# A tree layer with attention behind it: order of the trees, and where its queries are transposed

**Trace summary.** The page is one execution under the profiler, slowest core; times in us unless marked ns, Lnnn a source line. Parts: engine busy times, 40 slices in busy tenths (PEclk is TensorE's granted clock), DMA queues, the critical chain, the costliest instruction groups (busy, mean ns, idle before and its releaser), DMA issues.

```text
span 1887.6 us, 23521 instructions
## 1 busy us (share of the span) xinstructions
PE 1497.2 (79%) x8319; PEld 815.9 (43%) x8319; DVE 1179.4 (62%) x2202; ACT 877.5 (46%) x1309; POOL 279.3 (15%) x346
## 2 busy tenths in 40 slices
PE   1699999998538873991798999999958873878898
PEld 1243333332423463881344333333433462666566
DVE  7398889994866550104588899989355563444233
ACT  1317777778123620220323777777534521655222
POOL 3001111000001003005320100000001005524200
PEclk7799999999867976996879999999987976989999
DMA  4731466300037132531470222320078146876100
GB/s 157 172 108 19 93 149 153 73 1 2 1 83 141 20 112 80 174 116 54 101 196 1 35 35 35 40 30 2 1 157 179 19 121 205 268 222 202 47 14 23
DMA packets 126980, 171.91 MB, mean 91 GB/s; under 512 B 22903, under 2 KB 92523, under 8 KB 126736
## 3 DMA queue, kind: packets, MB, share of 16 engines
q1 hardware_dynamic: 111440, 138.60, 31.4%
q0 software_dynamic: 15424, 31.80, 5.3%
HBM read 100.73 MB, written 69.29 MB: 90 GB/s over the span
## 4 chain that ended last, share of the span: by engine, by line
PE 52%; DVE 24%; issue 8%; DMA 7%; ACT 4%; POOL 2%; SPq 2%; POOLq 0%; ACTq 0%; DVEq 0%
PE ps L627 13%; DVE arena L1153 13%; PE ps L574 10%; PE ps L649 4%; PE ps L749 3%; PE ps L760 3%; PE ps L844 3%; PE ps L865 3%; PE ps L795 2%; PE ps L586 2%; ACT arena L974 2%; PE ps L803 2%; PE ps L494 1%; DMA arena<-leaf_in 1%; DVE x L1283 1%
## 5 line engine op out<-in xcount | busy, mean ns | idle before, releaser
L1153 DVE TENSOR_REDUCE arena<-ps 128x2 f32<-128x1024 f32 (+2 forms) x800 | 675.5, 887 | 118.3 <-PE ps L574 63.1
L974 ACT ACTIVATE arena<-ps 128x1024 f32<-128x1024 f32 (+1 forms) x576 | 559.1, 1023 | 278.8 <-PE ps L649 276.6
L574 PE MATMUL ps<-k_stack,q_stack 48*128 48x512 f32 x1024 | 312.2, 484 | 69.2 <-DVE arena L1153 41.9
L627 PE MATMUL ps<-arena 128*32 128x512 f32 x2304 | 312.9, 615 | 4.0 <-ACT norm L966 2.5
L574 PEld LDWEIGHTS ps<-k_stack,q_stack 48*128 48x128 f32 x1024 | 126.6, 187 | 366.8 <-DVE arena L1153 313.5
L649 PE MATMUL ps<-q_stack,k_stack 50*128 50x512 f32 x1024 | 251.6, 431 | 5.1 <-DVE arena L1240 2.2
L1580 POOL DMA_DIRECT2D q_stack<-arena x128 | 66.0, 522 | 725.5 <-DVEq L1182 702.2
L649 PEld LDWEIGHTS ps<-q_stack,k_stack 50*128 50x128 f32 x1024 | 126.8, 187 | 49.1 <-ACT arena L974 31.5
L494 PE MATMUL ps<-ident,norm 128*128 128x128 f32 x192 | 43.9, 396 | 109.4 <-DVE norm L1093 108.8
L627 PEld LDWEIGHTS ps<-arena 128*32 128x32 f32 x2304 | 46.0, 108 | 91.8 <-issue 67.4
L494 PEld LDWEIGHTS ps<-ident,norm 128*128 128x128 f32 x192 | 34.6, 216 | 116.6 <-issue 108.9
(11 more groups left out here) (225 smaller groups left out, 1988.6 us busy)
## 6 DMA issues: line engine op xcount, KB each, us to landing
arena<-in_moe_w SPq DMA_DIRECT2D x16, 1024.0 KB, 8.0
q_stack<-q_parts SPq DMA_DIRECT2D x192, 64.0 KB, 5.5
k_stack<-k_parts SPq DMA_DIRECT2D x96, 128.0 KB, 6.2
leaf_in<-arena POOLq DMA_DIRECT2D x3, 4096.0 KB, 17.0
arena<-q_parts SPq DMA_DIRECT2D x96, 128.0 KB, 5.1
arena<-leaf_in SPq DMA_DIRECT2D x45, 256.0 KB, 3.6
leaf_out<-arena SPq DMA_DIRECT2D x45, 256.0 KB, 2.8
q_parts<-arena SPq DMA_DIRECT2D x16, 512.0 KB, 8.8
```

The source lines that it names most:

```text
L574: mm = pe.matmul(ps[:, bank + c - first, :], queries(a, gi, j, False, qc * CH + qt * P, P), keys(a, gi, j, False, kc * CH, CH), start=True ...
L627: mm = pe.matmul(ps[32 * j:32 * j + 32, 4, :], va[:, t, h * VW:h * VW + 32], probs[n % 2][:, j, :], start=(kt == 0), stop=(kt == a.ktiles ...
L974: act.activation(probs[n % 2][0:a.krows, 2 * pr:2 * pr + 2, :], ps[0:a.krows, 2 * pr:2 * pr + 2, :], ACT.Exp, scale=scale)\
L1153: dve.tensor_reduce(dst, src, AX.X, ALU.max).then_inc(s["mfree"], 1)
```

**Starting point.**

- median of 3 runs: 1893.03 us (1892.84 to 1899.62)
- profiled execution, its own time: 1889.37 us
- profiled execution, span: 1887.6 us
- mean granted TensorE clock: 0.897
- TensorE busy: 1497.2 us, 79%
- VectorE busy: 1179.4 us, 62%
- ScalarE busy: 877.5 us, 46%
- GpSimd busy: 279.3 us, 15%
- first leaf block to last eviction of one: about 1595 to 1739 us
- closing attention: about 1739 us to the end

**Task.**

```python
def _fff(x, node_w, node_b, w1, b1, w2, b2):
    cur = jnp.zeros((N,), jnp.int32)
    for _ in range(DEPTH):                       # DEPTH = 4
        score = jnp.einsum('nd,nd->n', xf, node_w[cur]) + node_b[cur]
        cur = 2 * cur + 1 + (score >= 0).astype(jnp.int32)
    sel = jax.nn.one_hot(cur - N_NODES, N_LEAVES, dtype=xf.dtype)
    hidden_all = jax.nn.relu(jnp.einsum('nd,ldh->lnh', xf, w1) + b1[:, None, :])
    hidden = hidden_all * sel.T[:, :, None]
    return (jnp.einsum('lnh,lho->no', hidden, w2) + sel @ b2).reshape(Bx, Sx, D)
...
q, k, v = _fff(x, *q_params), _fff(x, *k_params), _fff(x, *v_params)
attn = jax.nn.softmax(jnp.einsum('bqd,bkd->bqk', q, k) / sqrt(256), axis=-1)
x = x + jnp.einsum('bqk,bkd->bqd', attn, v)      # x here was layer-normed ahead of the trees
```

**Patch.** The trees come in the order keys, queries, values. The keys of two tiles each are transposed in blocks 51 to 58 and copied to SBUF by ScalarE, the queries in the same way in blocks 82 to 89. The attention loop has no transposes and copies of queries left. The values are gathered after the last block, with one semaphore for each half of eight tiles, and TensorE waits for a half ahead of the first product that needs it.

```diff
--- before.py
+++ after.py
@@ -37,7 +37,7 @@
 NBLK = N // P + NLEAF - 1
 SLOTS = (NBLK + 1) * P
 ROWW = D + 1
-TREES = (1, 2, 0)
+TREES = (1, 0, 2)
 VW = DH + 1
 VROW = H * VW + 15
 HALF = 64
@@ -439,12 +439,11 @@
         m.update({f"get{i}": sem(f"moe_get{i}") for i in range(4)})
         f = {n: sem("fff_" + n) for n in (
             "nodes", "nd", "oh", "cum", "cumrd", "xs", "xl", "tab0", "tab1", "in0", "in1", "in2", "in3", "turn", "xt", "bw", "hm", "hr",
-            "om", "oc", "b1", "b1in", "st0", "st1", "one", "kturn", "kcopy", "qturn", "qcopy", "sc", "mx", "ex",
+            "om", "oc", "b1", "b1in", "st0", "st1", "one", "kturn", "kcopy", "sc", "mx", "ex",
             "ptp", "ptev", "ptev_v", "o", "oev")}
         for i in range(3):
             f.update({f"{n}{i}": sem(f"fff_{n}{i}") for n in ("slots", "blocks", "put")})
-        f.update({n: sem(f"fff_{n}") for n in ("backk", "backv")})
-        f.update({f"backq{i}": sem(f"fff_backq{i}") for i in range(4)})
+        f.update({n: sem(f"fff_{n}") for n in ("backk", "backq", "backv0", "backv1")})
         s_out = sem("s_out")
 
         AT, base = {}, {n: 0 for n in s}
@@ -470,6 +469,7 @@
             return q_stack[gi % a.ring][p:p + STACK + 2 * maxima, qc, j // 2, first:first + count]
 
         TAB = 16 * 3
+        KTURN, QTURN = NBLK + 20, 2 * NBLK + 20
 
         def scalar_done(eng, n):
 
@@ -803,16 +803,19 @@
                     pe.matmul(ps[:, 4 + b % 2, 0:D], hb[b % 2][:, :], wb2[b % 3][:, 0:D],
                               start=True, stop=True).then_inc(f["om"], 1)
 
-                def keys_turn(u):
+                def token_turn(u):
                     if u == 0:
                         pe.wait_ge(f["backk"], 16 * NT)
                         pe.wait_ge(f["cumrd"], 3)
+                    if u == NT // 2:
+                        pe.wait_ge(f["backq"], 16 * NT)
                     if u >= 2:
                         pe.wait_ge(f["kcopy"], u - 1)
                     for k in range(KD):
                         for c in range(2):
                             mm = pe.transpose(ps[:, 6 + u % 2, (2 * k + c) * P:(2 * k + c + 1) * P],
-                                              back_k[:, 2 * u + c, k * P:(k + 1) * P], ident[:, :])
+                                              (back_k if u < NT // 2 else back_q)[:, (2 * u + c) % NT,
+                                                                                  k * P:(k + 1) * P], ident[:, :])
                     mm.then_inc(f["kturn"], 1)
 
                 pe.wait_ge(f["one"], 1)
@@ -823,22 +826,15 @@
                     hidden(b)
                     if b:
                         leaf_rows(b - 1)
-                    if b >= 2 * NBLK + 4 and b % 2 == 0 and b // 2 - NBLK - 2 < NT // 2:
-                        keys_turn(b // 2 - NBLK - 2)
+                    if KTURN <= b < KTURN + NT // 2:
+                        token_turn(b - KTURN)
+                    if QTURN <= b < QTURN + NT // 2:
+                        token_turn(b - QTURN + NT // 2)
                 leaf_rows(3 * NBLK - 1)
 
-                def queries_turn(t):
-                    if t % 4 == 0:
-                        pe.wait_ge(f[f"backq{t // 4}"], 16 * 4)
+                def scores(t):
                     if t >= 2:
                         pe.wait_ge(f["ex"], t - 1)
-                    for k in range(KD):
-                        mm = pe.transpose(ps[:, 2 * (t % 2), k * P:(k + 1) * P], back_q[:, t, k * P:(k + 1) * P],
-                                          ident[:, :])
-                    mm.then_inc(f["qturn"], 1)
-
-                def scores(t):
-                    pe.wait_ge(f["qcopy"], t + 1)
                     for kc in range(2):
                         for k in range(KD):
                             mm = pe.matmul(ps[:, 2 * (t % 2) + kc, :], fq_t[:, k, t * P:(t + 1) * P],
@@ -861,24 +857,21 @@
                     pe.wait_ge(f["ptev_v"], t + 1)
                     if t >= 2:
                         pe.wait_ge(f["oev"], t - 1)
+                    if t % 8 == 0:
+                        pe.wait_ge(f[f"backv{t // 8}"], 16 * 8)
                     for kt in range(S // P):
                         mm = pe.matmul(ps[:, 6 + t % 2, 0:D], f_pt[t % 2][:, kt, :], fv[:, (t // 8) * 8 + kt, :],
                                        start=(kt == 0), stop=(kt == S // P - 1))
                     mm.then_inc(f["o"], 1)
 
-                pe.wait_ge(f["kcopy"], NT // 2)
+                pe.wait_ge(f["kcopy"], NT)
                 pe.wait_ge(f["hr"], 3 * NBLK)
                 pe.wait_ge(f["oc"], 3 * NBLK)
-                queries_turn(0)
                 scores(0)
-                queries_turn(1)
-                pe.wait_ge(f["backv"], 16 * NT)
                 for t in range(NT):
                     turn_back(t)
                     if t + 1 < NT:
                         scores(t + 1)
-                    if t + 2 < NT:
-                        queries_turn(t + 2)
                     values(t)
 
             pe.wait_ge(s_const, 16 * 5)
@@ -1031,20 +1024,13 @@
                     if b + 1 < 3 * NBLK:
                         take_leaf(b + 1)
                     relu(b)
-                    if b >= 2 * NBLK + 4 and b % 2 == 0 and b // 2 - NBLK - 2 < NT // 2:
-                        u = b // 2 - NBLK - 2
+                    if KTURN <= b < KTURN + NT // 2 or QTURN <= b < QTURN + NT // 2:
+                        u = b - KTURN if b < QTURN else b - QTURN + NT // 2
                         act.wait_ge(f["kturn"], u + 1)
-                        act.activation(fk_t[:, :, 2 * u * P:(2 * u + 2) * P],
+                        c = 2 * (u % (NT // 2)) * P
+                        act.activation((fk_t if u < NT // 2 else fq_t)[:, :, c:c + 2 * P],
                                        ps[:, 6 + u % 2, :].rearrange("p (k n) -> p k n", k=KD), ACT.Copy)\
                            .then_inc(f["kcopy"], 1)
-                def take_queries(t):
-                    act.wait_ge(f["qturn"], t + 1)
-                    act.activation(fq_t[:, :, t * P:(t + 1) * P],
-                                   ps[:, 2 * (t % 2), 0:D].rearrange("p (k n) -> p k n", k=KD), ACT.Copy)\
-                       .then_inc(f["qcopy"], 1)
-
-                take_queries(0)
-                take_queries(1)
                 for t in range(NT):
                     act.wait_ge(f["mx"], t + 1)
                     if t >= 2:
@@ -1057,8 +1043,6 @@
                         act.wait_ge(f["o"], t - 1)
                     act.activation(f_pt[t % 2][:, 0:4, :], ps[:, 4, :].rearrange("p (k n) -> p k n", n=P), ACT.Copy)\
                        .then_inc(f["ptev"], 1)
-                    if t + 2 < NT:
-                        take_queries(t + 2)
 
             for n in range(SUBLAYERS):
                 layer_norm(n)
@@ -1614,7 +1598,7 @@
                             for k in range(3):
                                 pool.wait_ge(f[f"put{k}"], 16 * NT)
                         for t in range(NT):
-                            to, got = ((back_k, "backk"), (fv, "backv"), (back_q, f"backq{t // 4}"))[i]
+                            to, got = ((back_k, "backk"), (back_q, "backq"), (fv, f"backv{t // 8}"))[i]
                             pool.indirect_dma_start(
                                 to[:, t, :], None, leaf_out[i],
                                 bass.IndirectOffsetOnAxis(ap=f_slots[i][:, t:t + 1], axis=0),
```

**After the run.** Run time went down by 0.6%.

The changed kernel took 1885.78 us in the median of 14 runs (1879.42 to 1901.80), the kernel before 1897.46 us in the median of 14 (1887.56 to 1919.81). The ratio is 0.994, with a 95% interval of 0.9913 to 0.9966: 0.6% faster, on 1893.03 us a gain of 11.4 us with an interval of 6.4 to 16.5 us. A second comparison of the same two kernels, of 10 runs and 25, gave 0.9954 (0.9915 to 0.9992), with medians of 1894.13 and 1898.14 us. Single runs of one kernel spread over 22 us (changed) and 32 us (before), two to three times the gain, so the causes are read from stretches of the traces and not from totals.

What follows compares the result with a forecast made beforehand. TensorE was taken to set the pace in leaf blocks and closing attention, the eighth value gather's landing the attention's start. -9.4 + 1.0 - 2.9 + 3.8 = -7.5 us gave 1885.5 us, range 1880.5 to 1890.

Steps and rivals of the forecast that it cites:

- The start of the attention: Last leaf eviction to first product with the values: landing of the eighth gathered value tile sets the start, gain 9.4 us.
- The clock: First weighting of values: TensorE waits before it and may run at a lower clock, giving back about 1 us.
- The attention's tiles: Closing attention loop: thirteen query turns of 0.22 us leave it, 2.9 us less.
- The leaf blocks: Blocks with turns, 1.7 us each: sixteen cost 5.9 us, eight cost 2.1 us before, so 3.8 us are added.
- The case against the change: Turn blocks: ScalarE's four activations and late query gathers stretch each by 1.2 us, 19 us over sixteen, ending at 1897 us.
- the 0.5% line: Whole kernel: chances faster by over 0.5% 0.30, within 0.5% 0.66, slower by over 0.5% 0.04.

**Why the prediction was right, and which term of it was off.**

The prediction said 1885.5 us, 7.5 us or 0.4% below the time before; the measured median is 1885.78 us and the ratio puts the gain at 11.4 us, interval 6.4 to 16.5 us.

The main cause of the faster time is the shorter stretch from the last leaf block to the first product with the attention's values. Before, the queries came from the last tree and everything waited for their gather: 23.9 and 25.2 us in two traces. After, the first scores start at once, the values are gathered behind them, and the stretch is 16.4 and 14.8 us. With the one change that TensorE waits for all sixteen value tiles instead of eight, the stretch is 27.2 us, the time from the last leaf eviction to the end (the tail) grows from 140.1 and 137.6 us to 151.9 us, and no gain shows any more: the ratio to the kernel before is then 1.000 (0.9963 to 1.0037).

Point by point:

- The start of the attention. Forecast was a start set by the landing of the eighth gathered value tile, 14.5 us after the last eviction, 9.4 us earlier than before. The landing did set it in both traces, and the mean of two traces each went from 24.6 to 15.6 us, 9.0 us. With the values gathered early from another tree the start came at 12.8 us, so the landing and not the scores' own chain was the limit, by 2.0 to 3.6 us.
- The clock. About 1 us was expected to be given back since TensorE waits and may run the first product slowly. It took 5.30 us in one trace and 3.71 us in the other, against 3.47 us before: 1.0 us in the mean, as forecast. Only the slower one is the clock's: it stood behind a wait of 3.90 us, with a granted clock of 0.69 in its stretch, between the levels of 1.2 and 2.4 GHz; the faster one stood behind 1.94 us, at 1.00, which is 2.4 GHz, so its 0.24 us over the 3.47 us have another reason.
- The attention's tiles. Query transposes of 0.22 us leave each tile, which went from 8.00 to 7.78 us; the forecast for all tiles was 2.9 us less. With the query transposes put back into the loop alone, the tail grew by 1.95 us against the trace with the same start; counted from the first product to the last instruction of VectorE, without the store of the output behind it, it is 2.86 us (121.54 against 118.68 us).
- The leaf blocks. Here the term was mis-sized. A block with a turn was put at 1.7 us, sixteen of them at +3.8 us over the eight of before, with ScalarE's copy as one reason. Nine blocks with eight turns took 13.7 to 14.25 us, 1.55 us each, and 12.3 us without turns, so eight turns cost 1.4 to 2.0 us. TensorE was busy 13.62 of 14.00 us there and ScalarE 12.37: the transposes fill TensorE's gaps, and only what exceeds the gaps costs time. The case against the change, in which ScalarE's copies stretch each of sixteen blocks by 1.2 us to an end at 1897 us, didn't come: a turn added about 0.2 us. Its sum was also off, as -9.4 + 1.0 - 2.9 + 19 us would end at 1900.7 us. Blocks 35 to 92 grew by 0.8 us in the mean of two traces each (82.0 to 82.8 us), not by 3.8 us.
- What was not foreseen: the blocks before number 35. They took 57.3 us in both traces of before and 58.8 and 61.2 us after, 2.7 us more in the mean, 1.6 us of it in one stall before block 35. There VectorE waits for a store of leaf rows and TensorE for a load of the next ones, both issued on one queue behind the weights of the last tree. The store took 12.0 and 12.1 us to land in the two traces of before and 12.3 and 14.8 us after, the load 12.8 and 13.3 us and then 13.0 and 15.3 us. What lengthens them, and where the other 1.1 us come from, is open.

The sum of the traces: the tail fell from 149.3 to 138.8 us, 10.4 us; the leaf blocks grew from 139.3 to 142.8 us, 3.5 us; together 6.9 us faster. This lies inside the interval of the ratio, at its lower end, and near the 8.7 us that the second comparison of the two kernels gave (ratio 0.9954, 0.9915 to 0.9992). Where the other 4.5 us of the first ratio's centre come from, if they are there at all, isn't shown: the stages ahead of the change end 12 to 14 us apart in two traces of one and the same kernel.

That the forecast of the whole agrees with the traces' 6.9 us is partly luck: two misses in the leaf part, 3 us too much for the turns and 2.7 us too little for the first blocks, cancelled. That it met the median within 0.3 us is luck too. The gain by the ratio was 0.6% and not 0.4%, so it fell above the 0.5% line to which the forecast gave a chance of only 0.30, and ten more runs of the changed kernel had a median of 1894.13 us, against 1898.14 us for the kernel before.

The chain to the landing agrees with the Trainium skill. Its page "Perfetto Trace Analysis", section "DMA Instruction — SWDGE (GPSIMD)", states that the end in the profile of a DMA instruction that GpSimd issues is when its last descriptor is written, not when the data has moved. The trace agrees: a gather is busy on GpSimd for 0.99 to 1.00 us, and lands 2.82 us after its start. The page "DMA: Bandwidth & Descriptors", section "Anatomy of one DMA — SWDGE (gpsimd) path", fits about 2.0 us plus the bytes over 436e3 to a DMA on this path, which for a tile of 131072 bytes is an estimate of 2.3 us, against the 2.79 to 2.86 us of the gathers that ended the wait in the kernels with the new order.

**What to carry to other kernels.**

When the last producer feeds a consumer, make last the operand that the consumer needs latest: the work on the others then covers part of the store and the gather, here 9 us of 24. Split the wait for it at what the first step needs; with one wait for everything the ratio showed no gain any more. Work moved out of a loop that fills an engine into a stage where the same engine has small gaps gains only what fits into the gaps; here the move of the query transposes came out even (1.95 us less, 1.4 to 2.0 us more).

**What the hardware showed.**

Indirect gathers from GpSimd go at an even pace, 1.30 us from start to start for 128 rows of 1 KB, in all traces and whatever TensorE does, so a wait for sixteen of them is 10.4 us longer than for eight. What isn't even is the landing of the last store of leaf rows ahead of them: 1.79 us in both traces of the kernel before and in the one with the query transposes in the loop, 3.44 and 1.88 us in those of the changed kernel, 3.84 us in the one that waits for sixteen tiles. With both numbers the starts of the first product agree: 27.2 us are 16.4 + 10.4 + 0.4 us and 14.8 + 10.4 + 2.0 us. The traces show what goes with the long store. The DMA queues from the last eviction on, 1759.5 to 1763.2 us in the first trace of the changed kernel (packets, MB, share of the DMA engines' time):

```profile
q1 hardware_dynamic: 416, 0.39, 30.8%
q8 instruction: 1, 0.02, 1.9%
```

Beside the same 416 packets of the stores one packet of 16 KB was moved on the queue that brings instructions. The traces with 3.84 and 1.88 us have such a packet too, in the last one when the store was nearly done; the three with 1.79 us have none. No run was made to test this, so it is a cause that fits and isn't proven.

The kernel's spread of 20 us and more goes at least in part with TensorE's granted clock in stages that the change doesn't touch. The windows over the same 200 us of the kernel before (first) and the changed kernel (second), where both run the same program and the second is about 5 us behind at the start (length, busy us of TensorE, its weight loads, VectorE, ScalarE and GpSimd with counts, granted clock, DMA share, GB/s):

```profile
900.00:1100.00 200.00, 177.57 (x773) 76.79 (x773) 159.86 (x217) 88.95 (x109) 32.54 (x37) 0.90 0.35 75
```

```profile
900.00:1100.00 200.00, 176.00 (x679) 78.54 (x679) 150.19 (x203) 77.37 (x97) 36.38 (x40) 0.80 0.36 79
```

At a clock of 0.80 and not 0.90 (0.50 would be 1.2 GHz all the time, 1.00 is 2.4 GHz), TensorE got through 679 matmuls and not 773 in about the same busy time. The last matmul of the experts' layer ahead of this stretch (L760) started at 857.6 and 862.4 us, the last of the score matmuls L574 behind it at 1323.2 and 1339.8 us: 11.8 us were lost in between. Most of it was lost in one place, some 50 us long (before, then changed):

```profile
980.00:1030.00 50.00, 45.87 (x188) 22.20 (x191) 43.08 (x61) 12.04 (x13) 4.32 (x8) 0.85 0.01 1
```

```profile
980.00:1030.00 50.00, 47.94 (x112) 25.47 (x110) 34.15 (x52) 0.77 (x1) 4.14 (x8) 0.50 0.09 24
```

The changed kernel ran all of it at 1.2 GHz and fell from 5.7 to 16.6 us behind. In the second trace of the changed kernel the 200 us had 0.89. The two traces of the kernel before differ in the same way and at another place: from 110 to 150 us their clocks were 0.96 and 0.50, and the second fell from 2.0 to 13.2 us behind. So a stage in which TensorE sets the pace can cost 10 us more in one execution than in the next, with nothing changed in it; what sets it off isn't shown.
